# Spreading three blocking sequences of a gated delta-rule layer over places half a unit apart

### What does this kernel compute?

```python
qkv = x @ W_qkv;  a, bb, gate = split(x @ W_ab)          # 2048 -> 3*2048, and 16 + 16 + 2048
q, k, v = split(silu(causal_depthwise_conv(qkv, conv_w)))  # 16 heads of 128
beta = sigmoid(bb) * 2;  g = -exp(A_log) * softplus(a + dt_bias)
q = l2norm(q) * 128**-0.5;  k = l2norm(k)
# per head and token: the gated delta rule
S = S * exp(g);  S = S + outer(k, (v - k @ S) * beta);  o = q @ S
o = o * silu(gate)
o = o * rsqrt(mean(o * o) + 1e-5) * o_norm_w
x = layernorm(x + o @ W_o)
alpha = max(mean(abs(W)), 1e-5);  q_w = clip(round(W / alpha), -1, 1) * alpha
scale = max(abs(x).max(-1), 1e-5) / 127;  q_x = clip(round(x / scale), -128, 127) * scale
x = layernorm(x + q_x @ q_w.T + bias)
```

### What does the change do?

Each item of the list at which one engine waited for another and went on is split, so that an engine does one step at one place. The rounding `f2` becomes a load `f2l`, a scale and round on ScalarE `f2a`, a clip on VectorE `f2b` and a final step on ScalarE `f2c`, at the middles and ends of units; the load of `f1` gets a place half a block ahead of its sum. The head statistics `pm` become `p1` to `p5` and `p2`, `p4` at units 10 to 12, and their store comes at the end of unit 12 where it was unit 9; the copy of the columns moves to the end of unit 13. The output norm on VectorE and its store get an item `on` 0.03 of a step after `ss`. The row load `rl` is issued at 0.88 of a step without the last quarter of `indb`, which `rl3` loads at 0.955. The exponents `E` of chunks 0 and 1, and of 2 and 3, come one behind the other.

```diff
+MID = {10: "p1", 11: "p3", 12: "p5", 13: "ct"}
+END = {9: "pk", 10: "p2", 11: "p4", 12: "pm", 13: "cl"}
...
+            if u in MID:
+                dense.append((0.3 if u == 13 else 0.0, (MID[u], s)))
+            f = i - 12 * 16
+            if 4 <= s < 12 and u % 2 == 0:
+                dense.append((0.0, ("f1l", (s - 4) * 8 + u // 2)))
+            if 0 <= f < 128 and u % 2:
+                dense.append((0.0, ("f2a", f // 2)))
+            if 2 <= f <= 128 and u % 2 == 0:
+                dense.append((0.0, ("f2c", f // 2 - 1)))
             dense.append((1.05, ("pj", i, 2)))
             dense.append((1.05, ("pj", i, 3)))
...
-            if u == 9:
-                dense.append((0.0, ("pk", s)))
-                dense.append((0.0, ("pm", s)))
-            if u == 13:
-                dense.append((0.3, ("ct", s)))
+            if u in END:
+                dense.append((0.0, (END[u], s)))
             if 4 <= s < 12 and u % 2 == 1:
                 dense.append((0.0, ("f1", (s - 4) * 8 + u // 2)))
...
-            if 12 <= s < 20 and u % 2 == 1:
-                dense.append((0.0, ("f2", (s - 12) * 8 + u // 2)))
+            if 0 <= f < 128:
+                dense.append((0.0, ("f2b", f // 2) if u % 2 else ("f2l", f // 2)))
+            if f == 128:
+                dense.append((0.0, ("f2s",)))
...
-            L += [(t, ("kt", s, c)), (t + 0.012, ("E", s, c)), (t + 0.024, ("gram", s, c))]
+            L += [(t, ("kt", s, c)), ((0.004, 0.005, 0.190, 0.191)[c], ("E", s, c)), (t + 0.03, ("gram", s, c))]
...
-            t0, t1 = ((0.05, 0.50), (0.11, 0.56), (0.52, 0.95), (0.58, 0.99))[c]
+            t0, t1 = ((0.06, 0.50), (0.11, 0.56), (0.52, 0.95), (0.58, 0.99))[c]
...
-        L = [(0.94, ("rl", s + 2))] if s + 2 < NS else []
+        L = [(0.88, ("rl", s + 2)), (0.955, ("rl3", s + 2))] if s + 2 < NS else []
...
-                  (t + 0.125, ("S", s, c)), (t + 0.185, ("ss", s, c))]
+                  (t + 0.125, ("S", s, c)), (t + 0.185, ("ss", s, c)), (t + 0.215, ("on", s, c))]
...
             elif k == "rl":
                 s = it[1]
                 w.wait_ge(s_mps, 16 * (s + 1))
-                w.wait_ge(s_mm["ss"], 4 * (s - 1))
+                w.wait_ge(s_mm["ss"], 4 * (s - 1) - 1)
...
-                e.dma_start(out=indb[12:19, (s % 2) * D:(s % 2 + 1) * D],
-                            in_=mp_s[s, 3:10, :, :].rearrange("j p t -> j (p t)")).then_inc(s_as[s % 2], 16)
-            elif k == "ss":
-                _, s, c, _ = it
+                e.dma_start(out=indb[12:19, (s % 2) * D:(s % 2) * D + 1536],
+                            in_=mp_s[s, 3:10, 0:12, :].rearrange("j p t -> j (p t)")).then_inc(s_as[s % 2], 16)
+            elif k == "rl3":
+                s = it[1]
+                w.wait_ge(s_mps, 16 * (s + 1))
+                w.wait_ge(s_mm["ss"], 4 * (s - 1))
+                e.dma_start(out=indb[12:19, (s % 2) * D + 1536:(s % 2 + 1) * D],
+                            in_=mp_s[s, 3:10, 12:16, :].rearrange("j p t -> j (p t)")).then_inc(s_as3[s % 2], 16)
+            elif k == "on":
+                _, s, c = it
                 w.wait_ge(s_on, 4 * s + c + 1)
...
-            elif k == "f2":
+            elif k == "f2a":
                 b = it[1]
                 w.wait_ge(s_fl, 16 * (64 + b + 1))
                 w.wait_ge(s_fal, 1)
                 e.activation(fw[:, :], fw[:, :], AF.Copy, bias=MAGIC, scale=alpha_t[:, 1:2]).then_inc(s_fr, 1)
+            elif k == "f2c":
+                b = it[1]
                 w.wait_ge(s_fk, b + 1)
                 w.wait_ge(s_tn, 16 * b)
                 e.activation(ftrn[:, :], fw[:, :], AF.Copy, bias=-MAGIC).then_inc(s_fo, 1)
...
-            elif k == "ss":
-                _, s, c, u = it
+            elif k == "on":
+                _, s, c = it
                 G = 4 * s + c
                 w.wait_ge(s_rs, G + 1)
```

More of the change, by code:

```diff
@@ L155, in emit @@
         k = it[0]
-        if k in ("mask", "dec", "rl"):
+        if k in ("mask", "dec", "rl", "rl3", "on"):
             out.append(it)
@@ L183, in schedule @@
     finish(0)
-    out.append(("rl", 0))
+    out += [("rl", 0), ("rl3", 0)]
     run(front(0))
@@ L190, in schedule @@
                 owed[0] = 9.0
-                out.append(("rl", 1))
+                out += [("rl", 1), ("rl3", 1)]
             run(serial(s) + front(s + 1))
@@ L335, in stage_a @@
     s_as = [sem("rows_ld0"), sem("rows_ld1")]
+    s_as3 = [sem("last_rows_ld0"), sem("last_rows_ld1")]
     s_of = sem("of_st")
@@ L466, in sync_fn @@
                             in_=ofst[:, :]).then_inc(s_of, 16)
-            elif k == "f1":
+            elif k == "f1l":
                 b = it[1]
@@ L471, in sync_fn @@
                             in_=ffn_t[:, b * 512:(b + 1) * 512]).then_inc(s_fl, 16)
-            elif k == "f2":
+            elif k == "f2l":
                 b = it[1]
@@ L479, in sync_fn @@
                     tern_store(b - 1)
-                if b == 63:
-                    tern_store(63)
+            elif k == "f2s":
+                tern_store(63)
             elif k == "wo":
@@ L652, in tensor_fn @@
                 w.wait_ge(s_as[s % 2], 64 * (s // 2 + 1))
+                if c == 3:
+                    w.wait_ge(s_as3[s % 2], 16 * (s // 2 + 1))
                 e.matmul(ps[:, :], lST[:, (s % 2) * 512 + c * 128:(s % 2) * 512 + (c + 1) * 128],
@@ L812, in scalar_fn @@
                 e.activation(lnkq, pS[0:16, 0:256], AF.Ln, bias=L2EPS).then_inc(s_lkq, 1)
-            elif k == "pm":
+            elif k == "p2":
                 s = it[1]
@@ L902, in vector_fn @@
                     e.tensor_scalar(lsl, ga1, -1.0, LN2, op.mult, op.add).then_inc(s_gg, 1)
-            elif k == "pm":
+            elif k == "p1":
                 s = it[1]
@@ L919, in vector_fn @@
                 e.drain().then_inc(s_m4, 1)
+            elif k == "p3":
+                s = it[1]
                 w.wait_ge(s_mps, 16 * s)
@@ L926, in vector_fn @@
                 e.tensor_scalar(dgs[:, :], ident_f[0:16, 0:16], egs[:, 0:1], None, op.mult)
+            elif k == "p4":
                 e.drain()
@@ L936, in vector_fn @@
                 e.tensor_copy(piece(9), ee)
+            elif k == "p5":
                 e.drain()
@@ L943, in vector_fn @@
                 e.drain().then_inc(s_mp, 1)
-            elif k == "ct":
+            elif k == "cl":
                 s = it[1]
@@ L963, in vector_fn @@
                 e.drain().then_inc(s_fal, 1)
-            elif k == "f2":
+            elif k == "f2b":
                 b = it[1]
```

### Where does the old version spend its time?

How to read it: one execution, slowest core, us unless ns; L and a number is a source line. 1 busy time by engine, 2 the same in 40 slices (tenths; PEclk the granted TensorE clock), 3 DMA queues, 4 the chain that set the end, 5 groups by cost and what they waited for, 6 DMA issues and landing times. The chain is left out here.

```text
span 5016.2 us, 88389 instructions; the slowest of 8 cores (4983.5 to 5016.2 us)
## 1 busy us (share of the span) xinstructions
PE 4387.5 (87%) x28674; PEld 2307.9 (46%) x28674; DVE 2395.9 (48%) x5007; ACT 2613.0 (52%) x4487; POOL 1132.5 (23%) x1241
## 2 busy tenths in 40 slices
PE   7988988888887787778789899999989769999998
PEld 3544444444444443444445455444545434444444
DVE  2555554455444444444445555545555634444443
ACT  2455555555555555555556556556655434444443
POOL 2222222222222122222222222222322111111111
PEclk9999999999999998899899999999999879999999
DMA  9546555555554554555555557555555232222221
GB/s 153 101 93 112 111 107 100 109 107 107 101 103 103 102 109 91 104 106 102 105 110 105 99 105 122 102 102 101 99 96 92 87 132 93 84 98 92 96 93 68
DMA packets 212168, 514.49 MB, mean 103 GB/s; under 512 B 33541, under 2 KB 109976, under 8 KB 202384
## 3 DMA queue, kind: packets, MB, share of 16 engines
q0 software_dynamic: 83920, 294.19, 35.9%
q1 hardware_dynamic: 127808, 214.66, 13.7%
HBM read 736.03 MB, written 75.24 MB: 162 GB/s over the span
## 5 line engine op out<-in xcount | busy, mean ns | idle before, releaser
L591 PE MATMUL pD<-wo_sb 128*128 128x512 bf16 x8192 | 2084.2, 391 | 180.1 <-ACT vgb L770 121.9
L591 PEld LDWEIGHTS pD<-wo_sb 128*128 128x128 bf16 x8192 | 756.3, 100 | 961.5 <-issue 318.7
L1016 DVE TENSOR_TENSOR txz<-pA,txz 128x512 bf16<-128x512 f32 x1024 | 650.7, 684 | 242.5 <-PE pA L697 240.7
L759 ACT ACTIVATE xp<-pA 128x512 bf16<-128x512 f32 x896 | 510.8, 594 | 211.9 <-PE pA L690 166.6
L504 POOL DMA_DIRECT2D wo_sb<-w_t x512 | 294.7, 577 | 1055.3 <-PE pD L591 991.5
L533 POOL TENSOR_TENSOR wo_sb<-kqb 128x512 bf16<-128x512 bf16 x256 | 264.5, 1033 | 960.6 <-ACT kqb L770 902.0
L1141 PE MATMUL psA<-wo_sb,ofsb 128*128 128x512 bf16 x2048 | 455.2, 381 | 9.0 <-DMA ofsb<-of_s 9.0
L1164 PE MATMUL psB<-tern_sb,qxT 128*128 128x512 bf16 x2048 | 449.4, 380 | 5.8 <-DVE qxT L1258 5.8
L697 PE MATMUL pA<-txz,xp 128*128 128x256 bf16 x2048 | 335.6, 275 | 103.9 <-ACT xp L759 85.2
L770 ACT ACT_TABLE_LOAD x258 | 331.0, 1283 | 138.1 <-PE pD L606 112.6
L1052 DVE SCALAR_TENSOR_TENSOR ofst<-og,wnorm,rsb 128x512 bf16<-128x512 bf16 x128 | 108.2, 846 | 518.4 <-ACT rsb L860 518.4
(11 more groups left out here) (170 smaller groups left out, 5694.0 us busy)
## 6 DMA issues: line engine op xcount, KB each, us to landing
wo_sb<-w_t POOLq DMA_DIRECT2D x512, 512.0 KB, 5.9
wo_sb<-dg_s SPq DMA_DIRECT2D x336, 128.0 KB, 3.5
fw<-ffn_t SPq DMA_DIRECT2D x128, 256.0 KB, 3.7
xin<-x SPq DMA_DIRECT2D x32, 1024.0 KB, 5.0
y<-yb SPq DMA_DIRECT2D x32, 1024.0 KB, 4.7
wo_sb<-xT POOLq DMA_DIRECT2D x32, 512.0 KB, 12.6
of_s<-ofst SPq DMA_DIRECT2D x128, 128.0 KB, 2.7
ofsb<-of_s SPq DMA_DIRECT2D x32, 512.0 KB, 5.5
```

The lines of the kernel that those rows point to most:

```text
L591: mm = e.matmul(pD[i % 2][:, :], wq[:, wl + kt * 128: wl + (kt + 1) * 128], xf[:, sl + kt * T1: sl + (kt + 1) * T1], start=kt == 0, stop=k ...
L759: return e.activation(dst, src, AF.Copy, bias=0.0, scale=1.0)
L1016: e.tensor_tensor(v[:, 2 * j:2 * j + 2, 0:2, :], pA[u[0]][:, :].rearrange("p (h z t) -> p h z t", h=2, z=2), v[:, 2 * j:2 * j + 2, 0:3:2, ...
```

### How fast was the old version?

| what | value |
|---|---|
| median of 3 runs | 5014.41 us (5012.59 to 5018.65) |
| profiled execution, its time | 5017.75 us |
| profiled execution, span of the slowest core | 5016.2 us |
| TensorE (PE) busy | 4387.5 us, 87% |
| VectorE (DVE) busy | 2395.9 us, 48% |
| ScalarE (ACT) busy | 2613.0 us, 52% |
| GpSimd (POOL) busy | 1132.5 us, 23% |
| `fw<-ffn_t`, 128 loads of 256 KB, median from issue to landing | 3.7 us |
| `ACT_TABLE_LOAD` of ScalarE, mean of one | 1283 ns |

### Did it help?

The kernel went from 5016.53 us to 4550.1 us (medians of four executions each): 466 us faster.

A forecast was written before the change was run, and what follows sets the result against it. TensorE was taken to set the pace of the first 4090 us, the last 926 us untouched. Gains of 140, 39 and 25 us, about 205 us, gave 4810 us, range 4710 to 4900 us.

The forecast's parts named there:

- The FFN passes: First pass and rounding of the FFN weight: splitting them was counted at 140 us plus 39 us.
- the rounding stretch: 1260 to 2475 us, where the weight is rounded: loses about 210 us of TensorE's pace, two thirds (140 us) counted.
- the first pass's: First pass over the weight, two windows like that from 855 us: about 39 us lost in each, half of 78 counted.
- The head statistics: ScalarE stands 68.4 us there for VectorE, evicting nothing for TensorE; counted within 25 us shared with output norm and row loads.
- the undisturbed pace: Window from 2880 us: 2671 matmuls in 405 us, 6.6 per us at clock 0.98, taken as TensorE's reference rate.
- The output norm: VectorE stands 518.4 us for the norm's scale, mostly not a TensorE wait; counted within the shared 25 us.
- the 25 us given to all three: Gain counted for head statistics, output norm and earlier row loads together, over all 32 steps.
- The feared loss: Late rows, 3 us in each of 32 steps, two table loads per step, load waits merely moving: about 5070 us; slower 0.05.

### Why the direction was right and the size wrong

**The main cause.** In the kernel before, every engine walks one list in order, and at several places of it ScalarE and VectorE were held together, waiting for each other or for a load, while TensorE waited for them to evict its results. Cutting those places into steps half a unit apart took TensorE's waits from 628.7 to 283.6 us and made the kernel 466 us faster: alone, the two FFN passes gave 183 us, the head statistics 190, the row loads with the paired exponents 81 and the output norm 57. The four add up to 511 us, so they overlap by some 45. The last three recur in all 32 steps.

**The FFN passes: right.** The forecast compared TensorE's pace in the rounding stretch with a window without passes and counted two thirds of the loss there and half of the first pass's, 179 us. With the passes alone the kernel was 183 us faster, and its pace without passes did not change (2663 matmuls against 2671 in the window from 2880 us). Between 1260 and 2475 us it ran 917 matmuls more than the kernel before, 139 us at the forecast's 6.6 per us, against 140 counted. The two shares were estimates, so it is in part luck that they came out so closely. One place of the kernel before shows the mechanism (timeline from 1910 us; start, duration, engine, line, and in brackets the idle time before):

```profile
1910.82 0.75 DVE L1052 SCALAR_TENSOR_TENSOR ofst<-og,wnorm,rsb 128x512 bf16<-128x512 bf16 x1 [4.10 <-ACT rsb L860]
...
1911.64 0.32 SPq L465 DMA_DIRECT2D of_s<-ofst  x1
1912.06 0.38 SPq L476 DMA_DIRECT2D fw<-ffn_t  x1
...
1916.81 0.72 ACT L824 ACTIVATE fw<-fw,alpha_t 128x512 f32<-128x512 f32 x1 [5.53 <-DMA fw<-ffn_t]
1917.64 0.43 DVE L967 TENSOR_SCALAR fw<-fw 128x512 f32<-128x512 f32 x1 [6.07 <-ACT fw L824]
...
1918.21 0.63 ACT L827 ACTIVATE ftrn<-fw 128x512 bf16<-128x512 f32 x1 [0.68 <-DVE fw L967]
...
1919.47 0.59 PE L703 MATMUL pA<-txz,xp 128*128 128x128 bf16 x4 [7.77 <-ACT xp L759]
1919.86 1.91 PE L606 MATMUL pD<-qpre,wo_sb 128*128 128x512 bf16 x4
```

SyncE issues the load only behind the norm's store, which waited for VectorE. ScalarE then stands 5.53 us for the load, VectorE 6.07 us for ScalarE, and TensorE 7.77 us for an eviction that ScalarE would have done in 0.6. A wait of one engine became the wait of three.

**The head statistics: the step that failed.** The forecast took the window from 2880 us, without passes, for the undisturbed pace, and gave head statistics, output norm and row loads together 25 us over all 32 steps, on the ground that most of VectorE's wait for the norm's scale is not TensorE's; the statistics it did not work out. They gave 190, 57 and 81 us alone (the last with the paired exponents). In that window the kernel before ran 2671 matmuls at a granted clock of 0.98, the kernel after 2851 at 1.00: the reference itself was disturbed in every step. The forecast's row for the statistics was ScalarE's idle time ahead of the exponentials, 68.4 us, and that row leaves out that VectorE is busy meanwhile and afterwards with work that frees nothing for TensorE. The statistics in one step of the kernel before, VectorE's part of the timeline:

```profile
2990.66 0.68 DVE L1016 TENSOR_TENSOR txz<-pA,txz 128x512 bf16<-128x512 f32 x1
2991.26 0.46 DVE L911 TENSOR_TENSOR_SCAN mst<-one_r,gl 16x128 f32<-16x128 f32 x1
...
2993.20 0.22 DVE L921 CAST mpc<-mst 16x128 bf16<-16x128 f32 x1 [0.19 <-issue]
2994.03 0.21 DVE L923 CAST mpc<-mst 16x128 bf16<-16x128 f32 x1 [0.62 <-ACT mst L819]
...
2997.09 0.21 DVE L942 CAST mpc<-mst 16x128 bf16<-16x128 f32 x1
2997.56 0.69 DVE L1024 TENSOR_TENSOR tT<-pA,txz 128x512 bf16<-128x512 f32 x1 [0.26 <-issue]
```

From the scan at 2991.26 to the next eviction at 2997.56 are 6.3 us with 23 operations of 0.2 to 0.5 us and 1.1 us of waits that the timeline names. TensorE does not stand for all of it, so 32 times 6.3 us is not the price, though it comes near the 190 us. In the 9 us from 1 us before each scan, TensorE was idle for 134 us over the 32 steps in the kernel before and for 37 us with the statistics split. Over the whole span of that kernel its waits were 148.7 us shorter and its busy time 60.8 us. ScalarE and TensorE in the same step:

```profile
2993.13 0.20 ACT L816 ACTIVATE egs<-mst 16x1 f32<-16x1 f32 x1 [2.67 <-DVEq L919]
...
2995.24 0.60 ACT L770 ACTIVATE vgb<-pD 128x512 bf16<-128x512 f32 x1
...
2995.99 1.89 PE L591 MATMUL pD<-wo_sb 128*128 128x512 bf16 x8 [1.46 <-ACT vgb L770]
...
2999.59 0.38 PE L722 MATMUL pA<-Rb,tT 128*128 128x128 bf16 x4 [0.82 <-DVE Rb L1031]
```

TensorE's waits are here put down to a silu of ScalarE and to a VectorE operation behind the sequence; the statistics are named nowhere. Two runs cut the place in different ways. With only the hand-offs between the engines parted (ScalarE's logarithm, VectorE's first part and ScalarE's exponentials at places half a unit apart), and VectorE's last 17 operations in one piece of 4.0 us in the mean, the kernel was 167 us faster; with ScalarE's hand-off kept (its 68.4 us unchanged) and only the later work spread, 131 us. So the 68.4 us are not the price of the place: leaving them whole still gave 131 us, and splitting everything gave 190.

The steps without passes say more on the shares. From scan to scan, in the mean of all cores and of the ten intervals between steps 21 and 31, a step took 114.0 us in the kernel before, 109.2 us with the statistics fully split, 109.9 us with only the hand-offs parted and 112.1 us with only the later work spread. There the hand-offs are most of it, 4.1 of 4.8 us, and the 4.0 us of VectorE in one piece cost about 0.7 us a step more than the same work in smaller pieces. In the sixteen steps with passes, on the slowest core, spreading the later work alone gave 6.3 of the full split's 8.3 us a step. Why it gave more there stays open.

**The output norm: the reading held, the size did not.** The forecast said that most of VectorE's 518.4 us of waiting for the norm's scale is not TensorE's. With the norm's step moved alone, that wait fell to 210.9 us, and the 307 us bought 57 us; but these 57 are already more than the 25 us given to all three.

**The row loads and exponents: the pairs were not priced.** Two exponents one behind the other share a table: 37 loads stood before them instead of 114, and 77 fewer before the silus, 154 of 1.28 us, 198 us of ScalarE's time. VectorE's wait for the exponents fell from 200.1 to 6.7 us. Together with the earlier row loads this gave 81 us alone; TensorE's wait for the row loads fell from 35.4 to 13.6 us there, and what each of the two gave is not shown. The forecast had no term for the pairs. The Trainium skill, "ScalarE activation tables: per-element evaluation and per-set limits", section "What a function is on this engine", says that functions in one set need no switch and those in different sets are one table load apart; the trace agrees, with 1283 ns for each load.

**The feared loss did not come.** Parting the logarithm from the exponentials did cost two more table loads per step, 64 of 1.28 us in the kernel with the statistics alone, and that kernel was still 190 us faster. The rows did not come late: TensorE's wait for them was 36.5 us there against 35.4 us before. The forecast's 5070 us for this case does not follow from its prices either: 3 us in each of 32 steps and 64 loads of 1.28 us are 178 us and would have given about 5190 us. In the full change the pairs of exponents more than pay for them: 4397 ScalarE instructions against 4487.

**The clock had no term of its own.** Of the 468.6 us by which the profiled span fell, 123.5 us are TensorE's own busy time for the same instructions: the projection's matmuls went from 391 to 380 ns in the mean, those of the second stage stayed at 381. Of the 8192 projection matmuls, 382 took over 0.5 us before and 27 after; most others take 0.38 us. The forecast's comparison of paces contained the part in the rounding stretch, where the granted clock was 0.89 to 0.92 against 0.98.

### What carries over to other kernels?

When engines walk one list, price a place by TensorE's idle time around it, summed over all steps (134 us here), not by the idle time in the row of one instruction there (68.4 us): TensorE's own waits carry the name of whatever comes next in the list. Before a quiet window is taken as the undisturbed pace, look in it for work that recurs in every step. Cut such a place first where engines wait for each other, into one step per engine, with about the latency of each step between them (half a unit, 3.7 us, left 44.1 of the 144.6 us of ScalarE's wait for loads that land in 3.7 us), and keep functions that share a table together.

### What was not expected of the hardware?

A stall of TensorE can cost more than its length. Windows of the kernel before around the 7.77 us wait shown above:

```profile
1900.00:1911.70 11.70, 11.01 (x74) 5.42 (x71) 4.21 (x7) 7.95 (x16) 5.31 (x6) 1.00 0.48 79
1911.70:1919.40 7.70, 0.00 (x1) 0.00 (x0) 1.76 (x4) 1.91 (x4) 0.00 (x0) 0.74 0.56 146
1919.40:1922.00 2.60, 2.53 (x9) 0.95 (x9) 1.15 (x2) 0.57 (x2) 0.00 (x0) 0.50 0.00 0
1922.00:1925.00 3.00, 3.00 (x11) 1.02 (x11) 0.00 (x0) 2.97 (x3) 1.05 (x2) 0.50 0.61 161
1925.00:1930.00 5.00, 5.00 (x38) 3.26 (x37) 3.34 (x8) 2.32 (x7) 1.58 (x2) 0.94 0.27 39
```

The granted clock is 1.00 before the wait, 0.74 in the mean of the wait itself, and 0.50, the lower of the two levels (1.2 GHz), in the 5.6 us after it, in which TensorE is busy without a gap to speak of. It runs 20 matmuls there and 38, in part of other shapes, in the next 5 us. Four matmuls of 512 columns take 1.91 us at the lower level (line from 1919.86 above) and 1.03 us a few us later:

```profile
1929.84 1.03 PE L606 MATMUL pD<-qpre,wo_sb 128*128 128x512 bf16 x4
```

The Trainium skill, "TensorE: Matmul & The Clock Gate", section "What's actually happening", says that the clock has these two states and that a quiet array falls to the lower one; these rows agree.
